# Row maxima of attention scores in jobs of 512 keys, on four single banks

## What was changed

A maximum job covers 512 keys instead of 1024: one matmul into one bank, one reduction of 128x512, 16 jobs a head in a ring of four banks instead of 8 in a ring of two pairs. A job can run up to four ahead of VectorE, each with a semaphore wait of its own. A phase begins with a score tile and interleaves single score and maximum matmuls in a fixed order. The TensorE transpose of the maxima and the two VectorE operations behind it are gone. In their place VectorE, once all 16 half maxima of a head are there, makes the full maxima, their negated high part and the low part by three small reductions, and turns them with one 128x32 transpose in blocks of 32; four DMAs instead of two carry them to q. This comes at the end of phase 2 of the head two before, where before it was phase 1 of the head before. Behind the Sqrt of a group ScalarE computes an Exp of one column that nothing reads. The last part of the first stage, which takes the maxima of the first two heads, is changed in the same way.

```diff
@@ -56,13 +56,15 @@
     GH = P // HD
     QH = 512
     MASK_ROW, MAX_ROW, ROWS = 3 * HD, 3 * HD + 1, 3 * HD + 3
-    JOBS = 8
-    SUM_PAIR, TURN_PAIR = 0, 1
+    JOBS = 16
+    SUM_PAIR = 0
+    HI, LO, MAX, HALVES = 0, 8, 16, 32
...
         rows = bass.ds(gg * P + s * HD, HD)
-        wait(sp, self.score_ready, 2 * self.JOBS * (4 * g + j - GH + 1))
+        wait(sp, self.score_ready, self.JOBS * (4 * g + j - GH + 1))
...
         s = j % self.GH
         sp.wait_ge(self.rows_done, 4 * g + j + 1)
-        for n in range(2):
-            sp.dma_start(self.q_sb[self.MAX_ROW + n:self.MAX_ROW + n + 1, s, :].bitcast(F32).rearrange(
-                             "a (t q) -> a t q", q=P),
-                         self.negmax_rows[:, n, :].bitcast(F32)
+        for b in range(P // self.HD):
+            to = self.q_sb[self.MAX_ROW:self.ROWS, s, :].bitcast(F32).rearrange("a (n b c) -> a n b c", b=P // self.HD,
+                                                                               c=self.HD)
+            sp.dma_start(to[:, :, b, :], self.turned[b * self.HD:b * self.HD + 2 * self.KT, :]
                          ).then_inc(self.maxrow_in[s], 16)
 
     def max_job(self, pe, g, j, n):
@@ -132,39 +133,41 @@
         s, head = j % self.GH, 4 * g + j
         if n == 0:
             pe.wait_ge(self.qk_in[s], 7 * 16 * (g + j // self.GH + 1))
-        wait(pe, self.max_taken, self.JOBS * head + n - 1)
-        for half in range(2):
-            cols = slice(half * self.QH, (half + 1) * self.QH)
-            mm = pe.matmul(self.qk_max[:, (n + 1) % 2, half, :], self.q_sb[0:self.MAX_ROW, s, n * P:(n + 1) * P],
-                           self.k_sb[0:self.MAX_ROW, s, cols], start=True, stop=True)
-        mm.then_inc(self.max_ready, 1)
-
-    def turn(self, pe, g, j, jobs):
-
-        pe.wait_ge(self.max_taken, jobs)
-        pe.transpose(self.qk_max[0:self.KT, self.TURN_PAIR, 0, 0:P], self.negmax[:, j % 2, :],
-                     self.ident[:, :]).then_inc(self.turned, 1)
+        wait(pe, self.max_taken, self.JOBS * head + n - 3)
+        t, half = n // 2, n % 2
+        cols = slice(half * self.QH, (half + 1) * self.QH)
+        pe.matmul(self.qk_max[:, (t + 1) % 2, half, :], self.q_sb[0:self.MAX_ROW, s, t * P:(t + 1) * P],
+                  self.k_sb[0:self.MAX_ROW, s, cols], start=True, stop=True).then_inc(self.max_ready, 1)
 
     def take_max(self, dve, g, j, n):
 
         head = 4 * g + j
         dve.wait_ge(self.max_ready, self.JOBS * head + n + 1)
         if n == 0:
-            wait(dve, self.turned, head - 1)
-        dve.tensor_reduce(self.negmax[:, j % 2, n:n + 1], self.qk_max[:, (n + 1) % 2, :, :], AX_XY, ALU.max,
-                          negate=True).then_inc(self.max_taken, 1)
+            wait(dve, self.rows_done, head)
+        at = self.HALVES + n
+        dve.tensor_reduce(self.maxima[:, at:at + 1], self.qk_max[:, (n // 2 + 1) % 2, n % 2, :], AX_X,
+                          ALU.max).then_inc(self.max_taken, 1)
 
     def take_rows(self, dve, g, j):
 
-        head = 4 * g + j
-        turned = self.qk_max[0:self.KT, self.TURN_PAIR, 0, 0:P]
-        dve.wait_ge(self.turned, head + 1)
-        if j:
-            dve.wait_ge(self.maxrow_in[j - 1], 32 * (g + 1))
-        dve.tensor_copy(self.negmax_rows[:, 0, :], turned).then_inc(self.rows_hi, 1)
-        dve.wait_ge(self.rows_hi, head + 1)
-        dve.tensor_tensor(self.negmax_rows[:, 1, :], turned, self.negmax_rows[:, 0, :].bitcast(F32),
-                          ALU.subtract).then_inc(self.rows_done, 1)
+        head, KT = 4 * g + j, self.KT
+        dve.wait_ge(self.max_taken, self.JOBS * (head + 1))
+        halves = self.maxima[:, self.HALVES:self.HALVES + 2 * KT].rearrange("p (n o) -> p n o", o=2)
+        dve.tensor_reduce(self.maxima[:, self.MAX:self.MAX + KT], halves, AX_X, ALU.max).then_inc(self.parts_done, 1)
+        dve.tensor_reduce(self.maxima[:, self.HI:self.HI + KT].bitcast(F32R),
+                          halves,
+                          AX_X, ALU.max, negate=True).then_inc(self.parts_done, 1)
+        dve.wait_ge(self.parts_done, 3 * head + 2)
+        with self.nc.allow_low_precision(reason="the low part of a float32r pair"):
+            dve.tensor_reduce(self.maxima[:, self.LO:self.LO + KT].bitcast(F32R),
+                              self.maxima[:, 0:self.HD].rearrange("p (t n) -> p n t", n=KT)[:, :, 0:3:2],
+                              AX_X, ALU.add, negate=True).then_inc(self.parts_done, 1)
+        dve.wait_ge(self.parts_done, 3 * head + 3)
+        if not (isinstance(head, int) and head == 0):
+            last = j - 1
+            dve.wait_ge(self.maxrow_in[last % self.GH], 64 * (g + last // self.GH + 1))
+        dve.transpose(self.turned[:, :], self.maxima[:, 0:self.HD]).then_inc(self.rows_done, 1)
 
...
@@ -640,9 +645,10 @@
     NG = B * C // P
     KT = T // P
     TILES = ((0, 1, 2), (3, 4, 5), (6, 7))
+    ORDER = ("SMMSMSMMSSMS", "SMMSMSMMSSMS", "SMMSMSMS")
     PHASES = len(TILES)
     SCALE = float(HD) ** -0.5
-    assert GH == 4 and KT == 8 and T == 2 * QH and JOBS == KT
+    assert GH == 4 and KT == 8 and T == 2 * QH and JOBS == 2 * KT
     q_hi, q_lo, k_hi, k_lo, v_t, mask_f, mask_b = scratch
...
+        table = sb("table", [P, 1], F32)
...
-                    pe.wait_ge(maxrow_in[j], 32 * (g + 1))
+                    pe.wait_ge(maxrow_in[j], 64 * (g + 1))
...
@@ -859,21 +867,17 @@
                 for j in range(GH):
                     head = 4 * g + j
                     for p in range(PHASES):
-                        if p == 1 and has_head(g, j + 1):
-                            mx.turn(pe, g, j + 1,
-                                    JOBS * (head + 2) + len(TILES[0]) if has_head(g, j + 2) else JOBS * HEADS)
-                        for kt in TILES[p]:
-                            if kt == 4:
-                                scores(g, j, kt, 0)
-                            if has_head(g, j + 2):
-                                if kt == 1 and j == 1 and exists(g - 1):
+                        n = job = 2 * TILES[p][0]
+                        for what in ORDER[p]:
+                            if what == "S":
+                                scores(g, j, n // 2, n % 2)
+                                n += 1
+                            else:
+                                if job == 2 and j == 1 and exists(g - 1):
                                     pe.wait_ge(sums_taken, 2 * g)
-                                if kt == 4:
-                                    pe.wait_ge(mx.rows_done, head + 2)
-                                mx.max_job(pe, g, j + 2, kt)
-                            if kt != 4:
-                                scores(g, j, kt, 0)
-                            scores(g, j, kt, 1)
+                                if has_head(g, j + 2):
+                                    mx.max_job(pe, g, j + 2, job)
+                                job += 1
                         if p:
                             products(g, j, p - 1)
                         elif j:
@@ -943,6 +947,7 @@
             def root(f):
                 act.wait_ge(relu_done, f + 1)
                 act.activation(std, sq[:, :], ACT.Sqrt).then_inc(std_done, 1)
+                act.activation(table[:, :], ones[:, 0:1], ACT.Exp).then_inc(table_back, 1)
...
@@ -1045,11 +1050,11 @@
             def body(g):
                 for j in range(GH):
                     for p in range(PHASES):
-                        if p == 1 and has_head(g, j + 1):
-                            mx.take_rows(dve, g, j + 1)
                         if has_head(g, j + 2):
-                            for n in TILES[p]:
+                            for n in range(2 * TILES[p][0], 2 * TILES[p][-1] + 2):
                                 mx.take_max(dve, g, j + 2, n)
+                            if p == PHASES - 1:
+                                mx.take_rows(dve, g, j + 2)
```

More of the change, by code:

```diff
@@ L65, in __init__ @@
         self.scratch = scratch
+        self.nc = nc
         def sb(name, shape, dt):
@@ L78, in __init__ @@
         self.k_sb = sb("k_sb", [P, GH, T], F32R)
-        self.negmax = sb("negmax", [P, 2, self.KT], F32)
-        self.negmax_rows = sb("negmax_rows", [self.KT, 2, P], F32R)
+        self.maxima = sb("maxima", [P, self.HALVES + 2 * self.KT], F32)
+        self.turned = sb("turned", [P, self.HD], F32)
         self.ones = sb("ones", [P, self.HD], F32)
-        self.ident = sb("ident", [P, P], F32)
         self.qk_max = psum("qk_max", [P, 2, 2, self.QH])
@@ L86, in __init__ @@
         self.ones_done = sem("ones_done")
-        self.ident_in = sem("ident_in")
         self.qk_in = [sem(f"qk_in{i}") for i in range(GH)]
@@ L91, in __init__ @@
         self.max_taken = sem("max_taken")
-        self.turned = sem("turned")
-        self.rows_hi = sem("rows_hi")
+        self.maxima_clear = sem("maxima_clear")
+        self.parts_done = sem("parts_done")
         self.rows_done = sem("rows_done")
@@ L104, in constants @@
```

(29 more changed lines are left out.)

## The computation

```python
# x, kv: (8, 512, 1024); 16 heads of 32 channels, so 8 * 16 = 128 heads of 1024 x 1024
q = jnp.einsum('oc,bct->bot', Wq, x) + bq[None, :, None]      # k, v likewise from kv
attn = jnp.einsum('bhqd,bhdk->bhqk', q * scale, k)            # scale = 1/sqrt(32)
attn = jnp.where(kv_mask[:, :, None, :], attn, -jnp.inf)
attn = jax.nn.softmax(attn, axis=-1)
mean = jnp.einsum('bhqk,bhkd->bhqd', attn, v)
ex2 = jnp.einsum('bhqk,bhkd->bhqd', attn, v * v)
std = jnp.sqrt(jax.nn.relu(ex2 - mean * mean))
out = (masked_instance_norm(x) * std + mean) * mask
```

## The kernel as it stood

| | before |
|---|---|
| time, median of 3 runs | 2730.78 us |
| the profiled execution: its time | 2729.55 us |
| the profiled execution: its span | 2727.7 us |
| PE (TensorE matmul) busy | 2631.3 us, 96% |
| DVE (VectorE) busy | 2051.3 us, 75% |
| POOL (GpSimd) busy | 1865.0 us, 68% |
| ACT (ScalarE) busy | 1664.7 us, 61% |
| PE in the chain that ended last | 73% of the span |
| mean granted TensorE clock | 0.993 of full speed |

### One profiled run, no edit

How to read it: one execution, slowest core, us unless ns; L and a number is a source line. 1 busy time by engine, 2 the same in 40 slices (tenths; PEclk the granted TensorE clock), 3 DMA queues, 4 the chain that set the end, 5 groups by cost and what they waited for, 6 DMA issues and landing times.

```text
span 2727.7 us, 43785 instructions
## 1 busy us (share of the span) xinstructions
PE 2631.3 (96%) x11136; PEld 1432.5 (53%) x11136; DVE 2051.3 (75%) x2056; ACT 1664.7 (61%) x2948; POOL 1865.0 (68%) x790
## 2 busy tenths in 40 slices
PE   7999999989999999999999999999999999999995
PEld 5888888754444444444444444444444444444441
DVE  6555555568888888888888888888888788888885
ACT  4333333245666666666666666666666666666664
POOL 1000000047888888888888888888888888888882
PEclk9999999989999999999999999999999999999998
DMA  7666666522333333333333333333333333333332
GB/s 256 221 230 228 226 227 231 179 78 75 92 95 94 94 94 97 100 98 102 94 100 96 94 94 94 94 99 100 97 97 96 97 96 96 97 95 94 94 95 71
DMA packets 215444, 327.80 MB, mean 120 GB/s; under 512 B 83248, under 2 KB 135600, under 8 KB 215408
## 3 DMA queue, kind: packets, MB, share of 16 engines
q1 hardware_dynamic: 215408, 327.36, 40.6%
HBM read 190.65 MB, written 101.97 MB: 107 GB/s over the span
## 4 chain that ended last, share of the span: by engine, by line
PE 73%; issue 3%; ACT 2%; DMA 1%; DVE 0%; POOL 0%; ACTq 0%; SPq 0%; POOLq 0%; DVEq 0%
PE pv L840 34%; PE qk_max L138 19%; PE score L828 17%; PE qk_max L854 2%; ACT probs L911 1%; PE qk_max L145 1%; ACT L911 0%; DMA recip<-recip_rows 0%; DMA recip_rows<-recip_m 0%; ACTq L910 0%; POOL sq L1113 0%; POOLq L650 0%; SPq L779 0%; POOL mean_ L1112 0%; DMA v_sb_<-v_rows 0%
## 5 line engine op out<-in xcount | busy, mean ns | idle before, releaser
L911 ACT ACTIVATE probs<-score 128x512 f32<-128x512 f32 x2048 | 1069.0, 601 | 533.8 <-PE score L828 523.4
L154 DVE TENSOR_REDUCE negmax<-qk_max 128x1 f32<-128x1024 f32 x1024 | 1195.2, 1213 | 257.9 <-PE qk_max L138 257.9
L840 PE MATMUL pv<-probs,vv_sb 128*64 128x512 f32 x4096 | 963.4, 602 | 0.0
L1095 POOL TENSOR_TENSOR last<-last,probs 128x1024 f32<-128x1024 f32 x378 | 900.4, 2382 | 45.1 <-ACT probs L911 19.0
L1091 POOL TENSOR_TENSOR last<-probs 128x1024 f32<-128x1024 f32 x126 | 299.1, 2374 | 747.7 <-ACT probs L911 747.7
L138 PE MATMUL qk_max<-k_sb,q_sb 97*128 97x512 f32 x2048 | 704.6, 425 | 9.9 <-PEq L206 6.8
L828 PE MATMUL score<-q_sb,k_sb 99*128 99x512 f32 x2048 | 674.0, 405 | 36.0 <-ACT probs L911 36.0
L840 PEld LDWEIGHTS pv<-probs,vv_sb 128*64 128x64 f32 x4096 | 259.7, 136 | 484.8 <-issue 413.2
L138 PEld LDWEIGHTS qk_max<-k_sb,q_sb 97*128 97x128 f32 x2048 | 340.9, 189 | 304.8 <-issue 214.5
L828 PEld LDWEIGHTS score<-q_sb,k_sb 99*128 99x128 f32 x2048 | 386.1, 189 | 213.7 <-ACT probs L911 136.9
L995 DVE TENSOR_REDUCE first<-probs 128x512 f32<-128x1536 f32 x256 | 486.7, 1902 | 0.3 <-ACT probs L911 0.3
(11 more groups left out here) (70 smaller groups left out, 1755.3 us busy)
## 6 DMA issues: line engine op xcount, KB each, us to landing
q_sb<-q_hi SPq DMA_DIRECT2D x256, 128.0 KB
k_sb<-k_hi SPq DMA_DIRECT2D x256, 128.0 KB
raw<-x SPq DMA_DIRECT2D x32, 512.0 KB, 7.0
raw<-kv SPq DMA_DIRECT2D x32, 512.0 KB, 3.3
q_hi<-out_hi SPq DMA_DIRECT2D x32, 512.0 KB, 2.7
q_lo<-out_lo SPq DMA_DIRECT2D x32, 512.0 KB, 4.0
k_hi<-out_hi SPq DMA_DIRECT2D x32, 512.0 KB, 2.7
k_lo<-out_lo SPq DMA_DIRECT2D x32, 512.0 KB, 3.6
```

Source lines behind the costliest of these rows:

```text
L154: dve.tensor_reduce(self.negmax[:, j % 2, n:n + 1], self.qk_max[:, (n + 1) % 2, :, :], AX_XY, ALU.max, negate=True).then_inc(self.max_take ...
L840: mm = pe.matmul(pv[64 * half:64 * half + 64, :], vv_sb[:, j, kt, :], probs[:, j % 2, kt, cols], start=(kt == 0), stop=(kt == KT - 1))
L911: act.activation(probs[:, j % 2, kt, cols], score[:, bank_of(i), :], ACT.Exp, scale=SCALE).then_inc(probs_ready, 1)
L1095: pool.tensor_tensor(last5[:, :], last5[:, :], probs[:, j % 2, kt, :], ALU.add).then_inc(last_added, 1)
```

## Timing with the edit

The edit saved 3.1% of the run time.

The changed kernel takes 2647.37 us (median of 4 runs, 2647.09 to 2647.78) against 2730.67 us (2729.52 to 2732.72) for the kernel before in the same session: a ratio of 0.9694, 95% interval 0.9677 to 0.9711, or 83.3 us less.

A forecast was written before the change was run, and what follows sets the result against it. TensorE was taken to bound the second stage: 15.4 us of work plus about 0.6 us of stalls, 16.0 to 16.2 us a head against 16.67 us, near 80 us less over 128 heads: 2652 us, range 2600 to 2705 us.

The forecast's parts named there:

- The loss: TensorE, second stage: about 1.25 us of the 16.67 us a head is lost, mainly to waits for Exp and maximum banks.
- floor of 15.4 us: TensorE, second stage: 64 product-sized matmuls at 0.233 us each and 0.49 us of sums make 15.4 us a head.
- the 0.6 us that were to stay: TensorE, second stage: about 0.6 us a head of stalls stays, since VectorE still stands idle while products run.
- The table load: ScalarE: a 1.28 us load before the next Exp causes some of TensorE's 0.26 us a head of Exp waits; moved away.
- The turning: Maxima to q: TensorE's transpose goes, for which VectorE idled 1.0 us a head; no separate gain was given.
- VectorE's price: VectorE, per head: 16 x 0.63 = 10.1 us of maxima, 3.80 us first sums, about 0.8 us small operations; 14.9 us needed.
- The contrary case: VectorE: reductions cost 0.75 us each with waits, making it the bound at about 17 us a head, 2770 us; slower: 0.10.
- the wait of a maximum job for its pair of banks: TensorE, second stage: most of the 1.25 us a head lost beyond 0.26 us of Exp waits; one weight load stood 0.34 us.
- the ring: Maximum banks: jobs running four single banks ahead of VectorE should remove most of the bank waits.

## Afterwards

### Why the prediction was right, and where its reasons were off

The forecast was 2652 us, 2600 to 2705 us, and 2647.4 us was measured. The main cause is that TensorE, which bounds the second stage, no longer waits between its score and maximum matmuls, neither for Exp nor for a bank of maxima: a head takes it 15.98 us instead of 16.67 us (700 to 2500 us). Taken part by part, the kernel went from 2731 us to 2700 us by the one-column Exp and the turning on VectorE (19 and 11 us alone, 32 us together), to 2679 us by jobs of 512 in a ring of four in the old order, and to 2647 us by the new order.

What each part took away can be counted from the starts of the matmuls. Usual is 0.232 us from one score or maximum matmul to the next, and some 0.1 us more at a change to or from the products. What stands above that is put to the wait that the trace shows for the matmul, for its weight load or for the load ahead of it. Once a group ScalarE copies the softmax sums out of two of the banks that the maxima use, and the next maxima wait for that. In us a head, 700 to 2500 us:

| kernel | for Exp | for a bank of maxima | for ScalarE's taking of the sums |
|---|---|---|---|
| before | 0.44 | 0.40 | 0 |
| with the one-column Exp and the turning | 0.17 | 0.32 | 0.10 |
| and with jobs of 512 in a ring of four, old order | 0.29 | 0.02 | 0.09 |
| and with the new order: the changed kernel | 0.07 | 0.01 | 0 |

The waits fall by 0.76 us a head. Some 0.1 us a head of the changed kernel goes with no wait, a few ns at each matmul, so that not quite 0.7 us shows.

- The loss was put at 1.25 us a head over a floor of 15.4 us, and the bound at TensorE. Right in the main: a matmul of TensorE is under way in 1898.9 us of 1900 now, and 0.84 us of the loss were waits. The rest was no wait, as said below for the 0.6 us that were to stay.
- The table load was priced through the 0.26 us a head that TensorE waited for Exp. Right: putting the Exp of one column behind the root cut that wait from 29.9 to 6.6 us in 1900 us and the time by 19.4 us; leaving it out of the changed kernel cost 24.1 us. From start to start all the waits for Exp were larger, 0.44 us a head.
- The turning was given little. Right: alone it brought 11.1 us. VectorE's idle time behind the transpose did not bound anything.
- VectorE's price was 0.68 us for a reduction over 512 and about 0.8 us for the small operations; measured are 0.683 us and 0.86 us. Its sum was off: 10.1, 3.8 and 0.8 us make 14.7 us a head, not 14.9 us, and VectorE was busy 1688.8 us for 119.1 heads, 14.2 us each. The contrary case, reductions of 0.75 us that make VectorE the bound, did not come. How near it was: two more reductions a head, 1.25 to 1.37 us of work, made the kernel 33.4 us slower, 0.26 us a head.
- The term that was mis-sized is the wait of a maximum job for its pair of banks, to which the prediction gave most of the 1 us a head that was left beside Exp. These waits were 0.40 us, and they did go, as it said. But it gave the rest of the gain to the ring and said nothing of the order. With the jobs of 512 and the ring of four in the old order the waits for banks were gone, and yet the gain was only 21 us, since waits for Exp grew in their place; the order added 31.6 us. What it removes are waits for ScalarE, not for VectorE. The second of two successive score matmuls needs the bank of the score three before it, and weight loads of scores waited for Exp 556 times in 1900 us in the old order, 70 times in the new: 0.15 us a head. About as much was in two waits once a group, for Exp and for ScalarE's taking of the sums. Strict alternation with a maximum first came within 3.3 us of the changed kernel, scores first but in twos was 34.9 us slower; so the single interleaving is what counts.
- The order needs the small jobs. With jobs of 1024 from pairs of banks the same order made the kernel 103 us slower than the old order did (2803 against 2700 us): a pair is complete later and free later. And the small jobs need the depth: held to two banks ahead, the changed kernel took 3019 us. The small jobs alone bring 21 us and the order alone costs 103 us; the parts are not additive.
- The 0.6 us of stalls that were to stay were put down to VectorE standing idle in the products. That amount is there, but its cause is another, so that the sum came out by luck in this term. The first score after the products and the first product after a score each start about 0.1 us late: from start to start 0.34 and 0.32 us stand where 0.23 us is usual, 0.2 us for each of three phases, 0.6 us a head. The kernel before had the same, and the floor of 15.4 us left it out. The product matmuls use 64 columns of weights, the score matmuls 128. The Trainium skill, page "TensorEngine Tiling (Array Packing)", section "Tiling Modes", says that a change of the tiling mode drains TensorE; the trace is in line with that, with these 0.1 us at each change. The type of the operands changes at the same places (float32r for scores, float32 for products), and no run holds the two apart.

That the changes are the whole of what is left is not shown. Two phases a head instead of three, with a third fewer changes, made the kernel slower (2665 us), since ScalarE then was late with the group's sums (35.7 us of TensorE's idle time in 1900 us) and TensorE's granted clock fell to 1.2 GHz for 3.4 us after some of these waits. With three phases kept in the head that has the sums it took 2643 us, 4 us less than the changed kernel, where 19 us had been counted at most. Loads of maximum matmuls that wait for VectorE stand in its place (236 against 58 times): with the matmuls behind them 0.19 us a head against 0.01 us, which is enough for the missing 15 us.

### What to carry to other kernels

Read the waits of weight loads as well as those of matmuls: a load that waits on a semaphore loses its overlap, which no matmul's idle time need show. Their idle time is not the time lost; that is counted from the starts of the matmuls. Here 187 loads that waited for a pair of banks cost 0.40 us a head in 1800 us, and an order that avoided some 500 late loads in 1900 us, with two waits a group, was the largest single gain, 31.6 us. Where one engine feeds two consumers through small rings, interleave singly, so that each ring gets the time of the other's matmul, and make the unit of work as small as the ring needs. Test such parts together and apart, since a good order on coarse jobs was the worse of the two.

### What the runs showed of the hardware that was not expected

A change of the activation table took 1.28 us and no more in ScalarE's timeline: the load began 0.01 us after the Exps ended, and the root 0.01 us after the load. The Trainium skill, page "ScalarE: Activation LUTs", section "What ACT_TABLE_LOAD costs", gives the same load and a drain of about 1.38 us besides; no run here shows that drain.

Six reductions of 128x512 from PSUM in a row took 3.68 us on VectorE, 0.61 us each, where the mean duration of one is 0.683 us. So small jobs cost less in a row than their mean duration says.

The effect of the ring's depth is steep: four banks ahead 2647 us, two banks ahead 3019 us, with the same instructions.
